# Graph attention in two layers: a new order of the prelude, of ScalarE's copies in the change of layers, and of the shift product

**Profiler page.** How to read it: one execution, slowest core, us unless ns; L and a number is a source line. 1 busy time by engine, 2 the same in 40 slices (tenths; PEclk the granted TensorE clock), 3 DMA queues, 4 the chain that set the end, 5 groups by cost and what they waited for, 6 DMA issues and landing times.

```text
span 714.4 us, 17210 instructions
## 1 busy us (share of the span) xinstructions
PE 676.0 (95%) x6995; PEld 552.9 (77%) x6995; DVE 626.5 (88%) x1046; ACT 571.9 (80%) x746; POOL 71.4 (10%) x70
## 2 busy tenths in 40 slices
PE   2999999899999999999999999998899999999995
PEld 1688777677777777777777777788788888888884
DVE  5698799689999999999999999986989889898883
ACT  4997788588888889889889888856979679697661
POOL 4351012003001003003003002010000000000000
PEclk9999999999999999999999999999999999999998
DMA  8867576756676787776776778735786686876800
GB/s 253 278 232 265 198 245 211 233 178 218 230 261 211 234 255 244 239 243 219 247 232 219 246 232 234 169 67 114 168 196 153 158 184 147 194 179 146 192 17 17
DMA packets 210083, 142.17 MB, mean 199 GB/s; under 512 B 135312, under 2 KB 176592, under 8 KB 210000
## 3 DMA queue, kind: packets, MB, share of 16 engines
q1 hardware_dynamic: 208544, 138.66, 67.0%
q0 software_dynamic: 640, 2.10, 0.8%
q10 hardware_dynamic: 816, 0.27, 0.2%
HBM read 71.77 MB, written 35.68 MB: 150 GB/s over the span
## 4 chain that ended last, share of the span: by engine, by line
PE 64%; DVE 13%; issue 12%; ACT 9%; DMA 1%; POOL 0%; POOLq 0%; DVEq 0%; ACTq 0%
PE accs L670 11%; PE zp L672 11%; PE accs L548 8%; PE zp L523 5%; PE zp L519 5%; PE zp L521 5%; PE zp L520 5%; ACT gentle L785 5%; PE accs L551 3%; PE accs L552 3%; PE accs L554 3%; DVE split L1088 2%; DVE prob L1077 2%; DVE whole L1077 2%; PE zp L659 2%
## 5 line engine op out<-in xcount | busy, mean ns | idle before, releaser
L784 ACT ACTIVATE steep<-zp,shift,scale 128x1024 f32<-128x1024 f32 x128 | 154.3, 1205 | 64.4 <-PE zp L523 64.4
L672 PE MATMUL zp<-tables,split 128*128 128x258 f16 x784 | 173.0, 272 | 0.0
L670 PE MATMUL accs<-tables,mask 128*128 128x258 f16 x784 | 173.0, 273 | 0.0
L883 ACT ACTIVATE steep<-s_b,st 128x512 bf16<-128x512 f32 x256 | 161.2, 715 | 3.1 <-DVE split L1226 2.8
L785 ACT ACTIVATE gentle<-zp,shift,slope 128x1024 f32<-128x1024 f32 x128 | 153.5, 1199 | 0.0
L523 PEld LDWEIGHTS zp<-far,mask 128*128 128x128 bf16 x1024 | 79.4, 99 | 61.7 <-issue 2.2
L551 PE MATMUL accs<-hcat,split 128*128 128x129 f16 x672 | 119.5, 219 | 3.5 <-DVE split L1088 3.5
L1077 DVE TENSOR_TENSOR prob<-steep,gentle 128x1024 f32<-128x1024 f32 x84 | 102.7, 1223 | 19.4 <-ACT gentle L785 18.2
L552 PE MATMUL accs<-hcat,split 128*128 128x128 f16 x672 | 119.7, 221 | 0.0
L554 PE MATMUL accs<-hcat,split 128*128 128x129 f16 x672 | 119.3, 218 | 0.0
L1225 DVE TENSOR_TENSOR mask<-steep,adj_in 128x1024 bf16<-128x1024 bf16 x128 | 88.2, 689 | 25.8 <-PE zp L672 13.8
(11 more groups left out here) (171 smaller groups left out, 1067.3 us busy)
## 6 DMA issues: line engine op xcount, KB each, us to landing
adj_in<-in_adj_dram SPq DMA_DIRECT2D x64, 1024.0 KB, 6.4
mask_kept<-mask SPq DMA_DIRECT2D x64, 512.0 KB, 3.3
xs<-in_x_dram SPq DMA_DIRECT2D x8, 256.0 KB, 8.0
s_b<-st_kept SPq DMA_DIRECT2D x8, 256.0 KB, 3.9
out_dram<-u POOLq DMA_DIRECT2D x8, 256.0 KB, 4.7
adj_in<-mask_kept SPq DMA_TRANSPOSE x32, 6.4
w0all<-in_L_gnn_W_dram ACTq DMA_DIRECT2D x1, 256.0 KB, 4.6
a1b<-in_L_gnn_a_dram SPq DMA_DIRECT2D x1, 128.0 KB, 4.6
```

The costliest lines, as they stand in the source:

```text
L670: nc.tensor.matmul(U[j][:, 0:HT], over[:, r, blk], tables[:, 0, t, :], start=False, stop=(t == T - 1), skip_group_check=True)
L672: mm = nc.tensor.matmul(V[j][:, 0:HT], under[:, under_slot(c * K + k), blk], tables[:, 1, t, :], start=False, stop=(t == T - 1), skip_grou ...
L784: nc.scalar.activation(steep[:, r, :], zp[r][:, :], ACT.Exp, bias=shift[:, 8:9], scale=scale0[:, 0:1])
L883: ins = nc.scalar.activation(relu[:, n % RELU_RING, i * CW:(i + 1) * CW], s_b[:, c % 2, :], ACT.Relu, bias=st[:, t, 1:2])
```

**Timings so far.**

| | before |
|---|---|
| median of 3 runs | 716.16 us (714.66 to 716.19) |
| profiled execution, time / span | 716.23 / 714.4 us |
| granted TensorE clock | 0.995 |
| busy PE / DVE / ACT / POOL | 676.0 / 626.5 / 571.9 / 71.4 us |
| share of TensorE in the chain that ended last | 64% |

**Task.**

```python
# x: 4096 x 128 f32, adj: 4096 x 4096 int32 (0 or 1), W0: 4 x 128, b0: 4, W1: 128 x 128, a: 256 x 1
h = relu(layernorm(x))
e = leaky_relu(einsum('knd,md->knm', h[None] * W0[:, None], h) + b0[:, None, None], 0.2)
alpha = softmax(where(adj == 1, e[0], where(adj == 2, e[1], ...)))   # -9e15 elsewhere
x = x + alpha @ h
h = relu(layernorm(x)) @ W1
e = leaky_relu((h @ a[:128]) [:, None] + (h @ a[128:])[None, :], 0.2)
x = x + elu(softmax(where(adj > 0, e, -9e15)) @ h)
```

**Patch.** It has three parts. In the prelude, ScalarE loads one table, the square root is made by GpSimd, the three kinds of weights that only the general path uses are loaded and prepared later, VectorE's work is reordered, each ReLU releases its own transpose, and TensorE begins with 14 transposes of the identity. The product that spreads the second layer's column term (`spread_t`) goes behind the first projection and spans 382 of 512 columns; TensorE no longer waits for what VectorE makes of it, and ScalarE does before the last of the projected rows is copied. In the change of layers, ScalarE's copies and the VectorE work on them come two pairs later, the shares are made before the last low parts of the tables, the range checks and the flag go to chunk 1 and 2, and chunk 0 is closed from pair 3 of chunk 1 instead of pair 5.

```diff
-LAST_TURN_ST, LAST_KEEP_ROWS = (2, 10), (5, 13)
+LAST_TURN_ST, LAST_KEEP_ROWS = (2, 10), (7, 14)
+        def close1_from(c):
+            return 3 if c == 1 else 5
...
 # GpSimd
             make_rstd(0)
+            pool.wait_ge(w_ready, 2)
+            nc.gpsimd.tensor_tensor(root[:, :], w0abs[:, :], half[:, :], ALU.pow).then_inc(root_ready, 1)
+            pool.wait_ge(root_ready, 1)
...
 # TensorE
             def turn_h(g):
-                pe.wait_ge(h_made, g + 1)
                 for b in range(CB):
+                    pe.wait_ge(h_made, g * CB + b + 1)
...
             def spread_t():
-                pe.wait_ge(uT_kept, 1)
-                nc.tensor.matmul(accs[0][:, 0:CW], w1x[:, 1:2].to_broadcast([P, P]), uT[:, :], start=True, stop=True).then_inc(t_spread, 1)
-                pe.wait_ge(top_made, 1)
+                nc.tensor.matmul(accs[0][:, D + 2:CW], w1x[:, 1:2].to_broadcast([P, P]), uT[:, D + 2:CW], start=True, stop=True,
+                                 skip_group_check=True).then_inc(t_spread, 1)
+            def warm_up():
+                for n in range(WARM_UP):
+                    nc.tensor.transpose(accs[0][:, cols(n % CB)], ident[:, :], ident[:, :])
...
             pe.wait_ge(ident_set, 4)
+            warm_up()
             turn_h(0)
             sum_rho()
...
                 if k == PROJECT and c >= 1:
+                    project(c - 1)
                     if c == 1:
                         spread_t()
-                    project(c - 1)
...
                         if j == 0:
                             pe.wait_ge(base1_kept, 1)
-                        if j == 1:
-                            pe.wait_ge(flag_ready, 1)
...
 # ScalarE
             def keep_hW(c):
...
+                if c == 0:
+                    act.wait_ge(top_made, 1)
                 nc.scalar.activation(hWx[:, CB - 1, 0:D + 2], projected_to(c, CB - 1), ACT.Copy).then_inc(hW_kept, 1)
...
-            load_table(ACT.Sqrt)
+            load_table(ACT.Exp)
             make_h(0)
             act.wait_ge(w_ready, 1)
-            nc.scalar.activation(w0root[:, 1:2], w0root[:, 0:1], ACT.Sqrt).then_inc(root_ready, 1)
-            act.wait_ge(root_ready, 1)
-            load_table(ACT.Exp)
             keep_turned(0)
...
-                    if q % 4 == 0 and c == 0:
-                        act.wait_ge(st_made, q // 2 + 2 if q < K - 4 else C)
+                    if q % 2 == 0 and c == 0:
+                        act.wait_ge(st_made, q // 2 + 1)
                     relus(c, q)
...
-                        if q == 7:
+                        if q == 9:
                             keep_uT(C - 1)
-                        if q == 9:
+                        if q == 11:
                             keep_hW(C - 1)
                             scale_rows(C - 1)
-                        if q == 11:
+                        if q == 13:
                             for i in range(2):
                                 table_high(C - 1, i)
...
-                            act.wait_ge(h1_spread, 1)
-                            nc.scalar.activation(base[1][:, 0:D], accs[0][:, 0:D], ACT.Copy, scale=TINY).then_inc(base1_kept, 1)
                             act.wait_ge(share_made, 2)
-                    if c and q == 5:
+                    if c == 1 and q == 1:
+                        act.wait_ge(h1_spread, 1)
+                        nc.scalar.activation(base[1][:, 0:D], accs[0][:, 0:D], ACT.Copy, scale=TINY).then_inc(base1_kept, 1)
+                    if c and q == close1_from(c):
                         for j in range(CB):
                             scale_u(c - 1, j)
...
 # VectorE
             norm_stats(0)
+            prepare_w0()
+            norm(0)
             norm_stats(1)
-            norm(0)
-            prepare_w0()
             norm(1)
-            convert(0)
-            norm_stats(2)
             low_turned(0)
             low_g(0)
+            convert(0)
             set_shift()
+            norm_stats(2)
             norm(2)
...
-                        if q == 9:
+                        if q == 11:
                             total_h1()
-                        if q == 11:
+                        if q == 12:
                             keep_st(C - 1)
                             for i in range(2):
                                 fill(C - 1, i)
                         if q == 13:
+                            make_shares()
+                        if q == 14:
                             for i in range(2):
                                 table_low(C - 1, i)
-                        if q == 14:
-                            later()
-                    if c == 1 and q == 0:
+                    if c == 1 and q == 11:
+                        check_ranges()
+                    if c == 2 and q == close1_from(c):
                         set_flag()
-                    if c and 5 <= q < 10:
-                        close1(c - 1, q - 5)
+                    if c and close1_from(c) <= q < close1_from(c) + 5:
+                        close1(c - 1, q - close1_from(c))
```

More of the change, by code:

```diff
@@ L23 @@
 LEAST = 2.0 ** -10
+LEAST_W0 = 2.0 ** -16
 TOP0 = 15 * math.log(2.0)
@@ L44 @@
 EARLY_SUMS, KEEP_BASE0 = 13, 14
+WARM_UP = 14
 JOIN_G, HIGH_G, LOW_G = 7, 8, 12
@@ L50 @@
 LAST_TURN_U, LAST_PROJECT, LATE_SUMS = 4, 6, 12
-LAST_TURN_ST, LAST_KEEP_ROWS = (2, 10), (5, 13)
+LAST_TURN_ST, LAST_KEEP_ROWS = (2, 10), (7, 14)
+OK_AT = 300
 def two_layer_graph_attention(nc, x, adj, w0, b0, w1, a1, out):
@@ L111, in two_layer_graph_attention @@
         w0n = sb("w0n", [P, KINDS], F32)
-        w0root = sb("w0root", [P, 2], F32)
+        w0abs = sb("w0abs", [P, 1], F32)
+        root = sb("root", [P, 1], F32)
+        half = sb("half", [P, 1], F32)
         scale0 = sb("scale0", [P, KINDS], F32)
@@ L186, in two_layer_graph_attention @@
         x_landed = [sem(f"x_landed{g}") for g in range(GROUPS)]
-        w0_landed, w1_landed = sem("w0_landed"), sem("w1_landed")
+        w0_landed, w0_others_landed, w1_landed = sem("w0_landed"), sem("w0_others_landed"), sem("w1_landed")
         consts_set, ident_set, rest_set = sem("consts_set"), sem("ident_set"), sem("rest_set")
@@ L371, in _ @@
                 load_x(g)
+            sp.dma_start(w0all[:, 1:KINDS, :], w0[1:KINDS, :].rearrange("(a k) d -> a k d", a=1).to_broadcast([P, KINDS - 1, D])
+                         ).then_inc(w0_others_landed, 16)
+            sp.dma_start(w0T[:, 1:KINDS], w0[1:KINDS, :].rearrange("k d -> d k"), allow_slow_non_contiguous=True).then_inc(w0_others_landed, 16)
             sp.dma_start(w1x[:, 2:D + 2], w1).then_inc(w1_landed, 16)
@@ L422, in _ @@
             nc.gpsimd.memset(minus_half[:, :], -0.5).then_inc(consts_set, 1)
+            nc.gpsimd.memset(half[:, :], 0.5).then_inc(consts_set, 1)
             nc.gpsimd.memset(ones[:, :], 1.0).then_inc(consts_set, 1)
@@ L426, in _ @@
             nc.gpsimd.memset(ones_b[:, :], 1.0).then_inc(consts_set, 1)
-            pool.wait_ge(consts_set, 5)
+            pool.wait_ge(consts_set, 6)
             nc.gpsimd.affine_select(out=ident[:, :], in_=ones[:, :], compare_op=ALU.is_equal, fill=0.0,
@@ L680, in late_sums, with sum_oks @@
                                  start=True, stop=True).then_inc(h1_spread, 1)
+            def sum_oks():
                 pe.wait_ge(oks_made, 1)
-                nc.tensor.matmul(accs[0][0:1, CW:CW + 1], ok_sum[:, :], ones[:, 0:1], start=True, stop=True).then_inc(oks_total, 1)
+                nc.tensor.matmul(V[CB - 1][0:1, OK_AT:OK_AT + 1], ok_sum[:, :], ones[:, 0:1], start=False, stop=True,
+                                 skip_group_check=True).then_inc(oks_total, 1)
             pe.wait_ge(exped, PAIRS)
@@ L702, in _ @@
                         mix1(c, q)
+                    if c == 1 and q == K - ROUND:
+                        sum_oks()
             outside = load_flag(pe)
@@ L763, in make_h @@
                 for t in range(g * CB, (g + 1) * CB):
-                    ins = nc.scalar.activation(h_tile(t)[:, 0:D], xs[:, cols(t)], ACT.Relu,
-                                               bias=nmr[:, t:t + 1], scale=rstd[:, t:t + 1])
-                ins.then_inc(h_made, 1)
+                    nc.scalar.activation(h_tile(t)[:, 0:D], xs[:, cols(t)], ACT.Relu,
+                                         bias=nmr[:, t:t + 1], scale=rstd[:, t:t + 1]).then_inc(h_made, 1)
             def keep_turned(g):
@@ L773, in square @@
                 act.wait_ge(hT_high, 1)
-                nc.scalar.activation(squares, hT_hi[:, 0:CW], ACT.Square, scale=w0root[:, 1:2]).then_inc(squared, 1)
+                act.wait_ge(root_ready, 1)
+                nc.scalar.activation(squares, hT_hi[:, 0:CW], ACT.Square, scale=root[:, :]).then_inc(squared, 1)
             def convert(p):
@@ L829, in table_high @@
                 nc.scalar.activation(tables[:, i, slots(c), 0:TC], full[:, i, :, :], ACT.Copy).then_inc(table_hi, 1)
```

(45 more changed lines are left out.)

**Effect.** The kernel now needs 1.4% less time.

| | before | after |
|---|---|---|
| median | 716.12 us (714.66 to 716.19) | 705.97 us (705.24 to 706.94) |
| ratio, 95% interval | | 0.9864 (0.9844 to 0.9883) |
| profiled execution, span | 714.4 us | 703.3 us |
| granted TensorE clock | 0.995 | 0.997 |
| busy PE / DVE / ACT / POOL | 676.0 / 626.5 / 571.9 / 71.4 us | 676.7 / 627.7 / 570.4 / 53.9 us |

The account below looks back on a forecast made before the run. TensorE was taken to bound the kernel where the change acts. 3.1 + 4.0 + 1.1 + 0.5 = 8.7 us, less about 0.5 for new small waits, gave 708.0 us, range 704.8 to 711.5.

Parts of the forecast that it names:

- The shift product, forecast 3.1 us: Before the first projection: TensorE's wait for VectorE's shifts goes entirely once the spread product stands behind the projection, 3.1 us.
- The change of layers, forecast 5.6 us less half a microsecond of new waits: Between the layers: 4.0 us of waits for sides, 1.1 for scaled halves, 0.5 semaphore time, less about 0.5 for new waits.
- the other three of 4.03 us: Change of layers: of TensorE's four waits for sides the first stays, the other three go, about 4 us.
- 1.33 us for the scaled halves and their sums: Change of layers: the earlier closing of chunk 0 takes away TensorE's wait for its scaled halves, 1.1 us.
- The step on the copies: Change of layers: two pairs later ScalarE's copies find inputs nearly done, with the relus ahead of them already made.
- the 0.5 us that was put in for semaphore time: Change of layers: about 0.5 us of semaphore time around the removed waits goes with them.
- The half microsecond of new waits: Subtracted from the summed gain: about 0.5 us for new small waits.
- The prelude, forecast no difference: Start of the kernel: the first exponential moves little, counted 0, between 2 us won and 1.5 us lost.
- a delay of GpSimd's mask: Prelude: the second pair's mask on GpSimd, at 15.23 before, waits for later statistics; no separate size given.
- the table load that is saved, 1.28 us: Prelude: one table load of 1.28 us goes, but the first logits start about when they did.
- the two microseconds that the prediction allowed for it: Prelude: 2 us won at the first exponential if the warm-up keeps TensorE's clock high.
- The way to the other side: Later statistics starve the first chunk by several microseconds, layer-change waits move to the copies' new places: 717 us; slower 0.02.

**Why the prediction held, and which of its terms were wrong.**

The main cause of the faster kernel is that TensorE, which sets the time of both layers, lost two groups of waits. In the traces the change of layers gave 6.9 us between the last exponential of the first layer and the steady part of the second, and the new place of the shift product (`spread_t`, behind the first projection) 5.2 us at one point; the prelude took back 0.8 us or more. With the shift product's part alone on the kernel before, it took 711.02 us against 715.67; the kernel after with ScalarE's copies and the VectorE work on them at their old places took 709.51. The kernel went from 716.12 to 705.97 us. The forecast was 708.0 in a range of 704.8 to 711.5. It came near partly by luck: two terms were too small, 2.1 and 1.8 us, and a cost of the prelude that was put at nothing took back a part.

**The shift product, forecast 3.1 us, was 5.2.** The step was that taking off TensorE's wait ahead of the first projection gives what the wait lasted, 3.07 us. With this part alone on the kernel before, the exponentials behind that place came 5.22 us earlier against those ahead of it. The wait cost its own length, and then the clock: from 137 to 141 us of the kernel before the granted clock was 0.57, mostly the 1.2 GHz level, and the projection took 1.88 us where it takes 1.11 at 2.4 GHz. With the wait kept and three products that nobody reads issued into it, the clock stayed at 1.00 and the kernel took 714.51 us against 715.91. With six, which ended 1.96 us too late, it took 716.48 against 715.67, but 1.8 of the 1.96 us came back in the trace. So of the 5.2 us 3.07 is the wait, 1.7 to 1.8 the clock behind it, and about 0.3 what is left; that most of this is the product of 382 columns instead of 512 (0.81 us against 1.07) is read from the traces and was not run by itself. The price behind the gap was the term left out, though the row of the projection, 1.88 us, stood in the trace of before.

**The change of layers, forecast 5.6 us less half a microsecond of new waits, was 6.9.** Of TensorE's four waits for `sides` (what VectorE makes of ScalarE's `relus` and the mask) the forecast kept the first, and it stayed (1.63 before, 1.62 after); the other three of 4.03 us went, as forecast, and so did 1.33 us for the scaled halves and their sums. The reason given for the three was right for two of them. With the copies and their VectorE work back at the old pairs, and all else as after, the kernel took 709.51 us, 3.5 above the kernel after, and two waits of TensorE, 3.0 us, were back: this is half of the 6.9. The third did not come back. The rest is read from the traces and was not put back alone. The third wait, of 1.01 us, stood behind 1.9 us of VectorE's range checks that now run in chunk 1, and TensorE no longer has the flag's product there (0.19 us, behind a wait of 0.26). The scaled halves of chunk 0 started at 508.28 before, behind ScalarE's relus, and start at 496.57 after, with the last product of the chunk. The step on the copies, that two pairs later they find their inputs nearly done, did not come true as said: ScalarE stood 3.05 us at the copy of the turned rows (3.23 before) and 1.52 at the next (1.51 before). What changed is what lay behind: more relus were already made, and VectorE's waits for them fell from 2.93, 2.57 and 1.93 us to 0.52, 2.58 and 0.42, none with a wait of TensorE behind it. What was undersized is the price of one wait; the 0.5 us that was put in for semaphore time is seen in no run. Products overlap: those of the mixing start 0.06 us apart and each lasts 0.22, so a wait that is listed with 1.27 us, counted from the modelled end of the last product, holds the next one back by 1.44. Six waits went (1.27, 1.75, 0.26, 1.01, 1.12 and 0.21 us). If each hides 0.17 us, an estimate, that is about 1.0 us; with the 5.6 us listed for them and the flag's product of 0.19 that is 6.8. The half microsecond of new waits that was taken off did not come: no wait of TensorE after the first `sides` is left in the change of layers.

In the kernel before, ScalarE's waits for copies passed to VectorE, and two of the three from there to TensorE: behind VectorE's waits of 2.57 and 1.93 us TensorE stood 1.27 and 1.75 us, and behind the 2.93 us it did not stand. The Trainium skill ("PSUM — Partial Sum Buffer", section "Engine vs sequencer instructions") calls the queues of ScalarE and VectorE strict FIFO. The traces agree: with ScalarE standing 3.23 us at one copy, VectorE stood 2.93 us for relus that depended on nothing of that copy.

**The prelude, forecast no difference, cost 0.8 us in one trace and 1.85 by the medians (1.5 by the ratios to the kernel before).** The step took the start of the first exponential for the whole prelude. That exponential did move little (0.5 us earlier), but from pair 5 of the first layer on the gain was gone, and pair 7 came 0.83 us later: the later statistics of the third group, which the prediction saw as a delay of GpSimd's mask, delayed those of the fourth, VectorE's `norm(3)` waited for GpSimd's power ahead of the first `larger` (the maximum of a pair's exponentials), the low part of the second group came late, and TensorE stood 1.75 us. Of the 1.88 us by which the low part was late, 1.02 are the start of `larger` and 0.86 its own duration, 2.09 us instead of 1.23. GpSimd's mask itself moved from 15.23 to 19.56 us, and its delay cost the exponentials of its pair nothing. With that one call, `norm_stats(2)`, moved back ahead of the low parts, the kernel took 703.87 us, and with the whole old prelude 704.12. The new prelude's price thus hangs on one call. Once it was right, the table load that is saved, 1.28 us, and the other parts together were worth nothing that the runs can show: the two kernels differ by 0.25 us, within the spread of their runs. The warm-up's 14 products ended at 5.4 us, the next work came at 10.26, and the products from 15.4 on were at half the pace, 0.42 us apart, as before; the two microseconds that the prediction allowed for it were not won.

**Why the medians show more than one trace.** In one execution with this same prelude TensorE's clock fell behind the 1.75 us wait (granted 0.72 from 24 to 30 us), which moved pair 7 by another 1.69 us; in the profiled execution of the kernel after it did not (1.00). The four runs after lay at 705.24, 705.34, 706.59 and 706.94 us; with the call moved four runs lay between 703.71 and 704.19. The kernel before spreads in the same way, 714.47 to 716.29 in thirteen runs on one chip, and with its wait filled by three products ten runs lay between 714.31 and 714.63. This fits a clock that falls in some executions and not in others; only one execution of each kernel was seen in a trace. Of 26 runs of the kernel before, on two chips, six took at most 714.81 us and twenty 715.4 or more, none between, and the four with the highest granted clock, 0.997, are all among the six. Against the four of the six that were measured beside it (714.74 to 714.81) the shift product's part alone (711.02 us) gains 3.7 to 3.8 us, close to the wait and the shorter product without the clock. By this reading the 5.2 us is the gain where the clock fell, and the forecast of 3.1 missed less elsewhere; it is not shown, as no faster execution of the kernel before was traced. The Trainium skill ("TensorE: Matmul & The Clock Gate", Part 1, "What's actually happening") says of the clock's observation window that it is free-running and "doesn't reset when your kernel starts". The two traces of one prelude with different clocks are in line with that, and no run here looks at the window itself.

The way to the other side, 717 us by statistics that starve the first chunk and waits that move along with the copies, was half real. The statistics did come late, at a price of 0.8 to 2 us. The waits of TensorE did not move along.

**What to carry to other kernels.**

Price a wait of TensorE by three terms, not one: what it lasts, the overlap of products that it breaks (0.17 us here, read at one wait), and the pace of the products behind it, which the trace of before already shows as longer durations (1.88 us for a projection that takes 1.11 elsewhere). In a list of an in-order engine, put a copy behind work that is needed sooner. The engine may wait at the copy as long as before (3.05 us here against 3.23); what counts is whether those behind it still have work. When a prelude is reordered, follow every moved call to its last reader two or three pairs on, across GpSimd too, and not only to the first output.

**What the runs showed of the hardware that was not expected.**

- Behind a wait of 3.07 us the granted clock was 0.57 over 4 us, and behind one of 1.75 us it was 0.72 over 24 to 30 us, this only in one of two traced executions. With products that nobody reads issued into the first gap it was 1.00.
- The granted clock of a trace can miss the start of an execution: from 15 to 20 us it reads 1.00 before and after and 0.59 in the kernel with the copies put back, while the first products stand 0.42 to 0.43 us apart in all three, twice the 0.21 to 0.22 us of later ones. The spacing is the surer sign.
- An f32 product of 512 columns took about 0.89 us at the full clock (six in 5.31 us), and appears as two products in the trace.
- `larger`, 1.23 us otherwise, took 2.09 us at 22.76 us in the kernel after and 2.09 at 22.78 in the one with the copies put back, beside a mask conversion of GpSimd (22.73, 1.05 us). In the kernel before it kept its 1.23 us where it began first (30.49), and GpSimd's conversion beside it (30.73) took 1.90 us instead of 1.05. In both cases the one that began second was the longer by 0.85 or 0.86 us; no run took the two apart.
